# Embedding a patch in six steps of 128 rows: images loaded once, columns moved on the chip

**Trace summary.** One profiled execution on the slowest core, in us unless ns is written; L12 is line 12 of the kernel. 1 busy time (PEld: TensorE's weight loads), 2 busy tenths in 40 slices (PEclk: granted clock), 3 DMA queues, 4 the chain that ended last, 5 costly groups with the idle time before them and its releaser, 6 DMA issues. The chain is left out here.

```text
span 1774.2 us, 54687 instructions
## 1 busy us (share of the span) xinstructions
PE 1657.8 (93%) x16048; PEld 1287.3 (73%) x16048; DVE 1178.4 (66%) x3481; ACT 1181.2 (67%) x2754; POOL 983.3 (55%) x1555
## 2 busy tenths in 40 slices
PE   5999999999999999999999999999999986999998
PEld 4777777777777777777777777777777755888887
DVE  1466666666666666666666666666666656888886
ACT  0377777777777777777777777777777774666665
POOL 4455555555555555555555555555555514666664
PEclk8699999999999999999999999999999996999999
DMA  8545555555454544555455555555555202333332
GB/s 172 115 106 120 119 120 119 119 118 116 116 116 116 116 116 116 116 116 116 117 119 118 119 120 118 119 119 119 119 118 119 65 5 55 91 91 91 91 91 73
DMA packets 240020, 192.73 MB, mean 109 GB/s; under 512 B 20144, under 2 KB 239664, under 8 KB 239984
## 3 DMA queue, kind: packets, MB, share of 16 engines
q1 hardware_dynamic: 239984, 192.28, 46.0%
HBM read 165.71 MB, written 25.69 MB: 108 GB/s over the span
## 5 line engine op out<-in xcount | busy, mean ns | idle before, releaser
L480 DVE TENSOR_REDUCE rmax<-bank 98x2 f32<-98x392 f32 x1024 | 529.5, 559 | 255.9 <-PE bank L620 252.0
L373 ACT ACTIVATE probs<-bank 98x392 f32<-98x392 f32 x1024 | 491.9, 494 | 215.8 <-PE bank L628 207.8
L663 PE MATMUL bank<-xstep,w_embed 96*128 96x196 f32 x2048 | 447.8, 342 | 10.5 <-ACT hT L395 7.0
L319 POOL COPY xstep<-xin 96x392 f32<-96x392 f32 x512 | 415.2, 853 | 19.9 <-DMA xin<-in_x 19.9
L620 PEld LDWEIGHTS bank<-kT,qT 64*98 64x98 f32 x2048 | 223.4, 161 | 223.7 <-issue 220.4
L620 PE MATMUL bank<-kT,qT 64*98 64x196 f32 x2048 | 310.4, 271 | 59.0 <-ACT qT L383 55.5
L663 PEld LDWEIGHTS bank<-xstep,w_embed 96*128 96x128 f32 x2048 | 340.0, 194 | 13.2 <-issue 12.9
L628 PE MATMUL bank<-qT,kT 64*98 64x196 f32 x2048 | 303.1, 271 | 2.3 <-ACT probs L373 2.3
L602 PE MATMUL bank<-probs,vpad 98*32 98x196 f32 x4096 | 276.0, 341 | 0.3 <-ACT probs L373 0.3
L628 PEld LDWEIGHTS bank<-qT,kT 64*98 64x98 f32 x2048 | 213.3, 160 | 5.2 <-ACT probs L373 3.6
L328 POOL TENSOR_SCALAR ve<-mv 98x2 f32<-98x2 f32 x128 | 24.6, 192 | 304.1 <-DVE mv L522 304.1
(11 more groups left out here) (99 smaller groups left out, 2707.5 us busy)
## 6 DMA issues: line engine op xcount, KB each, us to landing
xin<-in_x SPq DMA_DIRECT2D x384, 196.0 KB, 3.5
xin<-in_x SPq DMA_DIRECT2D x384, 189.0 KB, 3.9
h_spill<-hT SPq DMA_DIRECT2D x128, 98.0 KB, 3.0
hin<-h_spill SPq DMA_DIRECT2D x64, 196.0 KB, 2.5
out<-fin SPq DMA_DIRECT2D x64, 196.0 KB
qT<-mT SPq DMA_DIRECT2D x256, 3.1 KB
oT<-in_L_tok_w SPq DMA_DIRECT2D x1, 384.0 KB, 3.6
oT<-in_L_attn_wo SPq DMA_DIRECT2D x1, 256.0 KB, 3.1
```

Source lines behind the costliest of these rows:

```text
L319: pool.tensor_copy(xstep[a.place % 2][:, per * j:per * j + per, :], steps[:, per * j:per * j + per, :]).then_inc(stepped, 1)
L373: nc.scalar.activation(probs[u // 2 % 2][:, e::2, :], P_SC[e][0:HALF, 0:2 * TOK], ACT.Exp)\
L480: nc.vector.reduce_max(rmax[a.place % 2][:, it, first:first + 2], P_MAX[u % 2][0:HALF, 0:2 * TOK].rearrange("p (q j) -> p q j", q=2), AX.X)\
L663: i = nc.tensor.matmul(P_EMB[:, 0:TOK], w_embed[:, step, :], xstep[a.place % 2][:, step, :], start=(step == 0), stop=(step == STEP - 1))
```

**Starting point.**

- measured, median of 3: 1778.78 us (1778.42 to 1780.63)
- profiled execution: 1776.01 us, span 1774.2 us
- granted TensorE clock: 0.98 of full
- busy share: PE, DVE, ACT, POOL: 93%, 66%, 67%, 55%
- DMA: 192.73 MB, q1 46.0% of the 16 engines
- one image to the next in phase 1: 10.97 us (embeddings at 805.24 and 914.93, ten images apart)
- embedding matmuls (L663): 447.8 us busy, 2048 records of 342 ns (two a step)
- gathering copies (L319): 415.2 us busy, 512 of 853 ns
- image loads (L254): 6 an image, 196 or 189 KB each, 3.5 and 3.9 us to landing
- SyncE's issue of the two short qT transfers: 1.38 us (at 913.57)

**Computes.**

```python
def _L0_tok_ref(img, w, b, patch_size):
    patches = img.reshape(B, C, Hp, p, Wp, p)
    patches = patches.transpose(0, 2, 4, 1, 3, 5).reshape(B, S, C * p * p)
    return jnp.einsum('bsk,ek->bse', patches, w) + b
...
h = _L0_tok_ref(x, L0_tok_w, L0_tok_b, 16)        # K = 3*16*16 = 768
h = h + _L0_attn_ref(_layernorm(h, axis=-1), wq, wk, wv, wo, gamma, beta)   # batch norm inside
h = h + _L0_ffn_ref(_layernorm(h, axis=-1), fc1_w, fc1_b, fc2_w, fc2_b)
```

**Modification.** Each image is loaded once, as 96 partitions (16 patch rows x 3 channels x 2 halves of the image's height). GpSimd gathers all 16 columns of a patch for one half of the tokens into `xcol`, as many elements as before. Six on-chip transfers an image then take `xcol` (16 partitions of 6,272 bytes each) to `xstep` with 128 partitions (16 patch rows x 8 groups of two columns). The embedding has 6 steps of 128 rows: 2, 1, 1 and 2 in the four quarters, where there were 2, 2, 2 and 2. Loads come one period earlier ahead of the image's turn, gathers too, and SyncE's order in a period becomes: moves, spill, shift rows, loads.

```diff
--- before.py
+++ after.py
@@ -26,8 +26,11 @@
 C = E // HEADS
 PAIRS = HEADS // 2
 SPLIT = 2
-STEP = PATCH // SPLIT
 XROWS = SPLIT * CH * PATCH
+GROUPS = 8
+PER_GROUP = PATCH // GROUPS
+STEP = CH * PER_GROUP
+KROWS = PATCH * GROUPS
 HID = 512
 HT = HID // 128
 EPS = 1e-5
@@ -86,7 +89,7 @@
         ident = sb("ident", [128, 128])
         identr = sb("identr", [128, 128], F32R)
         pairsum = sb("pairsum", [E, E])
-        w_embed = sb("w_embed", [XROWS, STEP, E])
+        w_embed = sb("w_embed", [KROWS, STEP, E])
         b_embed = sb("b_embed", [E, 1])
         w_q = sb("w_q", [E, E])
         w_out = sb("w_out", [E, E])
@@ -105,7 +108,7 @@
 
         phase1 = ctx.enter_context(ExitStack())
         lifetime[0] = phase1
-        xin = [sb(f"xin{k}", [XROWS, GRID, IMG]) for k in range(2)]
+        xin = [sb(f"xin{k}", [XROWS, GRID // SPLIT, IMG]) for k in range(2)]
         hT = [sb(f"hT{k}", [E, TOK]) for k in range(2)]
         st1 = sb("st1", [HALF, 2, 6])
         mv1 = sb("mv1", [HALF, 2, 2])
@@ -113,7 +116,8 @@
         rs1 = sb("rs1", [HALF, 2])
         xn = [sb(f"xn{k}", [HALF, 2, E]) for k in range(2)]
         qf = [sb(f"qf{k}", [HALF, 2, E]) for k in range(2)]
-        xstep = [sb(f"xstep{k}", [XROWS, STEP, TOK]) for k in range(2)]
+        xcol = [sb(f"xcol{k}", [XROWS, PATCH, HALF]) for k in range(2)]
+        xstep = [sb(f"xstep{k}", [KROWS, CH, SPLIT, PER_GROUP * HALF]) for k in range(2)]
         kst = sb("kst", [HALF, 2, HEADS, 4 * C])
         qst = sb("qst", [HALF, 2, HEADS, 4 * C])
         vpad = [sb(f"vpad{k}", [HALF, 2, HEADS, 2 * C]) for k in range(RING)]
@@ -143,7 +147,8 @@
         x_loaded = [sem(f"x_loaded{k}") for k in range(2)]
         h_spilled = [sem(f"h_spilled{k}") for k in range(RING)]
         shift_put = [sem(f"shift_put{k}") for k in range(RING)]
-        stepped = sem("stepped")
+        gathered = sem("gathered")
+        x_moved = [sem(f"x_moved{k}") for k in range(2)]
         embedded = sem("embedded")
         h_ready = sem("h_ready")
         tokens_out = sem("tokens_out")
@@ -193,7 +198,7 @@
         woT = oT[:, 3072:3584]
         w1T = oT[:, 3584:4096]
         m_sb = oT[:, 4096:4224]
-        raw_rows = oT[:, 4224:4992].rearrange("e (s p g c) -> e s p g c", s=STEP, g=SPLIT, c=CH)
+        raw_rows = oT[:, 4224:4992].rearrange("e (c s r) -> e c s r", c=CH, s=PER_GROUP)
         center = oT[:, 4992:5120]
         headmask = oT[:, 5120:5248]
         interp = oT[:, 5248:5376]
@@ -211,10 +216,11 @@
 
             for t in range(-lead, RING):
                 period(Image(0, t))
-            with eng.Fori(1, B // RING - 2) as i:
+            last = B // RING - max(2, -(-lead // RING))
+            with eng.Fori(1, last) as i:
                 for k in range(RING):
                     period(Image(i, k))
-            for t in range(B - 2 * RING, B + tail):
+            for t in range(RING * last, B + tail):
                 period(Image(0, t))
 
         block1 = nc.Block()
@@ -245,16 +251,30 @@
                 def load(img):
                     k = img.place % 2
                     if img.after(2):
-                        sp.wait_ge(stepped, img.plus(-2).total(CHUNKS, CHUNKS))
+                        sp.wait_ge(gathered, img.plus(-2).total(CHUNKS, CHUNKS))
                     settle(sp)
-                    for g in range(SPLIT):
-                        for c in range(CH):
-
-                            p, n = g * CH + c, IMG - g * STEP
-                            sp.dma_start(xin[k][p::SPLIT * CH, :, 0:n],
-                                         xv[img.index, c, :, :, g * STEP:IMG]).then_inc(x_loaded[k], 16)
+                    for c in range(CH):
+                        for f in range(SPLIT):
+                            p, y = c * SPLIT + f, GRID // SPLIT * f
+                            sp.dma_start(xin[k][p::CH * SPLIT, :, :], xv[img.index, c, :, y:y + GRID // SPLIT, :])\
+                                .then_inc(x_loaded[k], 16)
+
+                def move(img):
+                    k = img.place % 2
+                    sp.wait_ge(gathered, img.total(CHUNKS, CHUNKS))
+                    settle(sp)
+                    if img.after(2):
+                        sp.wait_ge(embedded, img.plus(-2).total(1, 1))
+                    settle(sp)
+                    for c in range(CH):
+                        for f in range(SPLIT):
+                            sp.dma_start(xstep[k][:, c, f, :], xcol[k][c * SPLIT + f::CH * SPLIT, :, :])\
+                                .then_inc(x_moved[k], 16)
 
                 def period(t):
+                    a = t.plus(6)
+                    if a.exists():
+                        move(a)
                     a = t.plus(4)
                     if a.exists():
                         sp.wait_ge(h_ready, a.total(1, 1))
@@ -268,11 +288,11 @@
                             sp.dma_start(qT[a.place][64 * e + AUG:64 * e + AUG + 1, :, :].bitcast(F32),
                                          mT[a.place % 2][PAIRS * e:PAIRS * e + PAIRS, :].bitcast(F32))\
                               .then_inc(shift_put[a.place], 16)
-                    a = t.plus(8)
+                    a = t.plus(9)
                     if a.exists():
                         load(a)
 
-                period_range(sp, period, 8, 0)
+                period_range(sp, period, 9, 0)
                 for k in range(RING):
                     sp.wait_ge(h_spilled[k], 16 * (B // RING))
 
@@ -306,18 +326,18 @@
                         pool.tensor_scalar(vpad[a.place][:, :, :, 0:C],
                                            xn[a.place % 2][:, :, :].rearrange("p t (h c) -> p t h c", c=C),
                                            1.0, 1.0, ALU.mult, ALU.mult).then_inc(v_ready, 1)
-                    a = t.plus(6)
-                    if a.exists():
-
-                        pool.wait_ge(x_loaded[a.place % 2], a.turn(2, 16 * SPLIT * CH))
+                    a = t.plus(7)
+                    if a.exists():
+
+                        pool.wait_ge(x_loaded[a.place % 2], a.turn(2, 16 * CH * SPLIT))
                         if a.after(2):
-                            pool.wait_ge(embedded, a.plus(-2).total(1, 1))
+                            pool.wait_ge(x_moved[a.place % 2], a.plus(-2).turn(2, 16 * CH * SPLIT))
                         settle(pool)
-                        steps = xin[a.place % 2][:, :, :].rearrange("p y (x s) -> p s (y x)", s=PATCH)
-                        per = STEP // CHUNKS
+                        columns = xin[a.place % 2][:, :, :].rearrange("p y (x s) -> p s (y x)", s=PATCH)
+                        per = PATCH // CHUNKS
                         for j in range(CHUNKS):
-                            pool.tensor_copy(xstep[a.place % 2][:, per * j:per * j + per, :],
-                                             steps[:, per * j:per * j + per, :]).then_inc(stepped, 1)
+                            pool.tensor_copy(xcol[a.place % 2][:, per * j:per * j + per, :],
+                                             columns[:, per * j:per * j + per, :]).then_inc(gathered, 1)
                     a = t.plus(4)
                     if a.exists():
 
@@ -450,12 +470,11 @@
                 dve.wait_ge(pads_set, 2)
                 nc.vector.tensor_copy(identr[:, :], ident[:, :]).then_inc(rows_ready, 1)
 
-                raw_by_channel = raw.rearrange("e (c p g s) -> e c s p g", c=CH, g=SPLIT, s=STEP)
+                raw_by_channel = raw.rearrange("e (c r s) -> e c s r", c=CH, s=PER_GROUP)
                 for c in range(CH):
-                    nc.vector.tensor_copy(raw_rows[:, :, :, :, c], raw_by_channel[:, c, :, :, :])\
-                        .then_inc(rows_ready, 1)
-                for g in range(2):
-                    turned(g + 1, w_embed[:, 4 * g:4 * g + 4, :], bank[g][0:XROWS, :])
+                    nc.vector.tensor_copy(raw_rows[:, c, :, :], raw_by_channel[:, c, :, :]).then_inc(rows_ready, 1)
+                turned(1, w_embed[:, 0:4, :], bank[0][:, :])
+                turned(2, w_embed[:, 4:STEP, :], bank[1][:, 0:E * (STEP - 4)])
                 dve.wait_ge(w_loaded, N_W)
                 turned(3, woT, bank[2][:, :])
                 turned(4, w1T, bank[3][:, :])
@@ -550,9 +569,9 @@
 
                 pe.wait_ge(rows_ready, 1 + CH)
                 for s in range(STEP):
-                    i = nc.tensor.transpose(bank[s // 4][0:XROWS, E * (s % 4):E * (s % 4) + E],
-                                            raw_rows[:, s, :, :, :].rearrange("e p g c -> e (p g c)"), ident[:, :])
-                    if s % 4 == 3:
+                    i = nc.tensor.transpose(bank[s // 4][:, E * (s % 4):E * (s % 4) + E],
+                                            raw_rows[:, s // PER_GROUP, s % PER_GROUP, :], ident[:, :])
+                    if s in (3, STEP - 1):
                         i.then_inc(setup_pe, 1)
                 pe.wait_ge(w_loaded, N_W)
                 for k in range(HT):
@@ -652,18 +671,18 @@
                             if t.exists():
```

(28 more changed lines are left out.)

**Forecast.** TensorE, 93% busy, was taken to set phase 1's pace of 10.97 us an image. A gain of 18 to 26 us in 128 images led to 1757 us as likeliest, 8 times in 10 between 1730 and 1779.

**Outcome.** The kernel now needs 2.6% more time.

The changed kernel takes 1827.09 us (median of 4 runs, 1822.03 to 1831.18); the kernel before, on the same chip, 1779.7 us. The ratio is 1.0262 (1.0232 to 1.0292): 47 us slower, where 1757 us was predicted. Medians are those of all runs, and ratios leave out runs in the chip's slower state; this matters only for the last experiment, which has one such run.

What follows compares the result with a forecast made beforehand.

Steps and rivals of the forecast that it cites:

- strongest way to a slower kernel: SyncE's queue: issues of 0.75 us and more, crowded by moves, stretch the period to 11.3 us, about 1820 us.
- all slower outcomes together: Whole kernel: slower by over 0.2%, chance 0.14, against 0.78 for faster and 0.08 for within 0.2%.
- The upper figure: SyncE, 15 transfers an image: 12 x 0.75 + 1.38 + 0.35 = 10.7 us, which just fits into the period.
- two of its terms: Parts of SyncE's 10.7 us: twelve issues at 0.75 us; no term for gaps between groups.
- almost two periods of slack: The six on-chip transfers an image: off TensorE's path, with this much time to spare.
- the bytes moved stay about equal: Transfers of one image: 1.2 MB against 1.16 MB.
- the second quarter win 0.14 us: Second quarter: the turn of kst, gated by the kT copy, starts at 915.32, 0.14 us earlier.
- the third nothing: Third quarter: the turn of qst already follows ynT, which hangs on an exponential, so almost nothing is won.
- 0.15 us of latency: Between the end of a ScalarE copy and the turn on TensorE: about 0.15 us, read from ynT in the third quarter.
- 18 to 26: Phase 1 in total: a gain of 0.14 to 0.2 us an image, 18 to 26 us in 128 images.
- the added stage: Start of the kernel: one more stage, costing some 2 to 4 us.

Runs made afterwards that it cites:

- the last experiment: The kernel before with only six spare SyncE issues an image added (16 rows of 256 bytes into a tile never read): 1817.32 us, ratio 1.0168.

**Why the prediction was wrong.**

**The main cause, which was named but given too small a chance.** The changed kernel is slower because SyncE, which issues every transfer, became what paces it. Before, it issued 9 an image and waited 3.8 us an image; with 15 its cycle is 11.40 us and it does not wait once from 400 to 1200 us, while TensorE needs 10.67 us. Shown by: the changed kernel at 11.43 us an image with no wait of SyncE from 400 to 1200 us; three loads of double size in place of six, with every byte and every move kept, 1738.3 us in place of 1827.1; and the old kernel with six spare issues of 4 KB, 1.7% slower (1.4% to 2.0%). The prediction had this as its strongest way to a slower kernel, at 11.3 us an image and 1820 us, and gave 0.14 to all slower outcomes together. Of the 55 us between the two profiled executions, some 9 lie at the end of phase 1 and are not SyncE's; the part on the clock below has them.

**The step that failed.** It was the estimate that SyncE's issuing still fits into the period and costs nothing. It said that SyncE would "probably" need 6 to 8 us an image, because a load has half as many rows now and a transfer with 128 rows costs 0.35 us, like the spill. Both were wrong. A load's issue takes 580 ns with 7 rows a partition just as with 14, and a move 598 ns, even though its destination has 128 partitions. The kernel before had shown it already: two issues of 3 KB took 1.38 us, so the time does not follow the size. The upper figure, "10.7 us, which just fits", was the better estimate, but two of its terms were off. Twelve issues at 0.75 us are 9.0 us, where loads and moves took 4.57 + 3.84 = 8.4; and the gaps between SyncE's groups, 1.2 us an image in the changed kernel, were put at nothing. Measured, 10.2 + 1.2 = 11.4 us. It was also held against the old period of 10.97 us, and not against the 10.67 us that TensorE needs once it has less to do.

**Which wait it becomes.** TensorE hardly waits for what was added. The embedding waits 17.6 us for the moves in the whole run, three times; the scores wait 77.5 us for the two tiny transfers of shift rows that share the queue. The prediction gave the moves almost two periods of slack, and this was wrong too. There are two `xstep` tiles, so the moves of an image can be issued only when the embedding two images before is done, and this image is embedded one period later. With three loads the moves were issued from 799.66 us, 0.1 us after that embedding, and their tile was read at 812.34: some 6.6 us behind the landing, an estimate from the last issue and 2.8 us to landing. In the changed kernel, where SyncE is behind, the moves of 798.77 to 802.61 are read at 806.53, some 2.3 us behind their landing (the same estimate with 2.2 us). That it was wrong did not decide the time, as the waits show. The shift rows are issued after them (803.37) and needed before them (a period of TensorE begins with the scores), so the wait shows there. The prediction did not look at the old transfers behind the new ones.

**Is it bytes?** Only to a small part. With an eighth of the moved bytes the kernel still took 1804.9 us, which keeps 67 of the 89 us between the changed kernel and the one with three loads. With all of them and fewer issues it took 1738.3 us at a higher share of the DMA engines (54.3% against 38.6%). Bytes matter a little through SyncE: its cycle was 11.27 us with the small moves, 11.40 with the full ones. That the bytes moved stay about equal was right, and beside the point.

The Trainium skill, "DMA: Bandwidth & Descriptors", section "Issuing engines are not separate DMA queues", says that the time on the sequencer to initiate a DMA is usually small relative to the DMA itself. Here an issue takes 0.58 us and a load lands 2.4 us after it begins, so one by one that holds; but landings overlap and issues follow one another (six moves in 3.84 us, each 2.2 us to landing), and fifteen issues set the pace. The Trainium skill, "Perfetto Trace Analysis", section "What "DMA-bound" means", lists this case: the issuing engine's track solid with DMA slices. The changed kernel's trace agrees in the main: groups of issues fill 10.2 of SyncE's 11.4 us, and it has no wait in 800 us.

**TensorE's side: right mechanism, gain too small.** In the second and third quarter of a period one embedding step is left of two, and what follows it on TensorE is a turn (transposes) that also needs a copy by ScalarE: kT in the second quarter, ynT in the third. The prediction let the second quarter win 0.14 us and the third nothing, since these copies gate them. With SyncE relieved, the third wins nothing: its turn starts 0.16 us behind ynT. The second wins more. Between the end of the kT copy and the turn 0.15 us of latency was assumed; in the changed kernel kT ends at 809.41 and the turn starts at 809.47, and with three loads the turn follows the start of the embedding by 0.29 us, where it was 0.53 before. That is 0.24 us, not 0.14. In all, the period went from 10.96 to 10.67 us, 0.29 us an image or 37 us in 128, not 18 to 26; where the last 0.05 us come from was not followed up. The kernel with three loads, 40 us faster than before, has this gain: its 127 steps from first to last image are 42 us shorter in the profile, with 2.6 us lost at the start and 3.7 at the end of phase 1. The changed kernel cannot show it, since SyncE paces.

**The start.** 2 to 4 us were estimated for the added stage and then left out of the forecast: 1757 us is the time before less 22 us. In the runs the first copy that marks an image is 7.2 us later in the changed kernel, and 2.6 us with three loads (40.0 against 37.4).

**The clock.** TensorE's granted clock fell from 1.00 to 0.97 in the steady stretch, with a drop to the 1.2 GHz level after waits of 1.09 and 1.69 us. In the changed kernel this is a consequence: SyncE keeps its 11.3 us through the drop and does not wait for TensorE in the whole stretch. With two embedding steps added back, the clock was at 0.98 and the time 1833.9 us. At the end of phase 1, where SyncE no longer paces, the clock does cost time, some 9 us of the changed kernel's profiled execution (43.3 us at 0.60, where the kernel before took 34.6 at 0.95). SyncE's issues are not the reason for that part: with half of the moves left out, a kernel faster than the one before, the same end took 43.3 us at 0.60, and with the moves cut to an eighth of their bytes, where SyncE paces, 35.1 us at 0.93. Why the clock is low at that end in some executions stays open.

**What to carry to other kernels.**

An engine that only issues transfers has a budget like any other: add up its issues for one period and the gaps between them, and read its own waits, before adding transfers. What it costs here is 0.3 to 0.65 us for each issue, by the transfer's shape and hardly by its bytes, so merge transfers (here by choosing which tokens form a half, so that the rows of both lie at one stride) before splitting work over more of them. When such a queue fills up, the delay need not show at the new transfers: look at every transfer behind them, here two of 3 KB, and at which one is needed first. And count the slack of a transfer from the moment its tile comes free: two tiles give one period and not two.

**What the runs showed of the hardware that was not expected.**

- An issue on SyncE took 580 ns for a load of 98 KB and for one of 196 KB, and 648 ns for 3 KB of shift rows; one eighth of the bytes shortened a move from 598 to 589 ns.
- The shape changes it more than the size: a 196 KB load into 32 neighbouring partitions took 317 ns, and the same bytes into 16 partitions with a stride of six, 580 ns. A move from 16 neighbouring partitions stayed at 599 ns. Which property of the shape does it was not tried.
- After pauses of 1.1 and 1.7 us the granted clock was 0.50 for some 10 us in the changed kernel; with six spare issues in the kernel before there was, after a pause of 1.2 us at 579, a stretch of about 30 us at half clock although TensorE was nearly always busy in it (11.00 of 11.00 us from 599 to 610).
- The end of phase 1, behind the last image's kst copy, took from 35.1 us at a granted clock of 0.93 to 46.1 us at 0.53, in kernels that do the same work there (302 matmul records on TensorE in both the kernel before, 35 us at 0.95, and the changed one, 43 us at 0.60).
